# An expert combine in a 24-unit feed-forward pipeline: scaling and addition two units after the mixing, in mid-unit, and gathers at one group per unit

## The chip, the cores and the metric

One Trainium2 (trn2) chip, one of its cores. The metric is device time in microseconds of one execution of the whole program.

## The reference, cut to what matters

The program is an audio tower of two layers on 4 sequences of 750 positions with 256 features: a smoothing filter and a projection, attention, a feed-forward layer with a dense and a sparse path, a second attention with a window of 128, and a feed-forward layer in 8-bit integers. The change lies in the first feed-forward layer:

```python
dense_out  = h1 + rmsnorm(silu(h1 @ w1) * (h1 @ w3) @ w2, ff_norm_w)     # h1: after this path's own attention
probs      = softmax(xt @ router_w);  topw, topi = top_k(probs, 2)
eo         = (silu(xt @ ew1[e]) * (xt @ ew3[e])) @ ew2[e]                # each of 8 experts
moe_out    = sum(topw[:, :, None] * sel, axis=1)                         # sel: the two chosen experts' rows
sparse_out = rmsnorm(moe_out, moe_norm_w)
h          = h + dense_out + sparse_out
```

## The kernel before, in words

The 3000 positions are 24 tiles of 125 rows; `h`, `[125, 24, 256]` in f32, stays in SBUF. `ffn_program` (from L1698) does the feed-forward layer in one block, with one instruction stream for each engine, kept in step by semaphores.

**Dense path.** It has UNITS = 24 units: 6 chunks of 4 tiles (`CT`), each against 4 slices of the hidden width (`SL`). Unit n is a *head* (two halves of the hidden slice, each 12 matmuls of 500 columns, PSUM banks 0 to 3) and a *tail* (24 matmuls of 256 columns into the chunk's two banks). TensorE's order is head(n), tail(n-1), head(n+1), tail(n). Between them, for each half: ScalarE's silu (`unit`, L2013), VectorE's product with the other half (`gate`, L2164), ScalarE's rounded copy (L2021, which waits for tail(n-1), since it overwrites what that reads), VectorE's remainder (`lows`, L2170, which tail(n) waits for). head(n+1) waits for gate(n).

Units 0 to 7 come first, then 54 tiles of expert rows (T1, U, T2, Dn), whose results go to `scratch_slot_out` in DRAM, then units 8 to 23. At units 13, 17 and 21, VectorE takes a finished chunk's variance, normalises it and adds it to `h` (`finish`, L2184 and L2151); POOL supplies the root (`root`, L2114).

**Expert combine.** It is spread over units 8 to 22, in 12 groups (`GATHERS`) of two tiles (`GT`), through a ring of five groups (`GOT`) in `c_rows`. For group g:

- POOL gathers at unit g + 7 (group 0 at unit 8 with group 1): four indirect DMAs (L2135), two for each tile. From group 5 on it first waits until `h_upd` says that group g - 5 has been added, since that frees the ring's place.
- ScalarE weighs the first row (`moe_weigh`, L2036) at the end of unit g + 10; VectorE mixes in the second (`mix`, L2194) there.
- In unit g + 11, at its end: ScalarE's squares (`moe_squares`, L2044), VectorE's `moe_variance` (L2199), POOL's `moe_root` (L2118), VectorE's `moe_finish`: it waits for the root, scales two tiles (L2210), and adds them to `h` (L2151). VectorE issues variance, the mix of the next group, and then the finish.

On POOL the order in a unit is: the chunk's root where there is one, the gathers, `moe_root`, early steps.

**Early steps.** The next attention's first 16 steps for sequence 0 are placed by hand into units 14 to 22 (`EARLY`): "h" means in mid-unit, ahead of `lows` and of the tail, "t" at the end. On VectorE ("t", 14) is the layer norm of tiles 0 to 5 (L1359 to L1369) and needs groups 0 to 2 in `h`; ("t", 15) and ("h", 16) are the low parts of its transposes (L1375); ("t", 16) and ("h", 17) are rope products (L1386); ("t", 18) is a remainder of 1500 columns (L1408). TensorE does the transposes (L1036) and the projections with them. POOL has the root of the norm at ("t", 14) and the third parts of query and key (L1306) at ("t", 17) and ("t", 19).

`additions()` replays VectorE's order of additions to `h` and yields the counts of `h_upd` that others wait for.

Of the kernel before, what the change touches and what calls it, by code (L numbers as in the profile page):

```python
# [1698 lines left out]
GATHERS = 12  # L1699
GT = NTILES // GATHERS  # L1700
GOT = 5
GATHER_AT = {8: range(0, 2), **{n: range(n - 7, n - 6) for n in range(9, 19)}}
MOE_AT = {n: n - 10 for n in range(10, 22)}
XB = 6
EARLY = {"pe": {("t", 15): (1, 2), ("h", 16): (3,), ("t", 16): (4, 5, 6, 7), ("h", 17): (10, 11, 12, 13)},
# [39 lines left out]
def ffn_program(nc, keep, io, h, ident, routing, scratch, cleared, s, early, dw_raw):  # L1745

    with ExitStack() as stack:
# [56 lines left out]
        def additions():  # L1804

            done, chunks, groups = 0, {}, {}
            for c in range(PRE):
                done += CT
                chunks[c] = done
            for n in range(PRE_UNITS, UNITS):  # L1810
                if n % SL == 1 and n > PRE_UNITS + SL:
                    done += CT
                    chunks[n // SL - 1] = done
                if n - 1 in MOE_AT:
                    done += GT
                    groups[MOE_AT[n - 1]] = done
            return chunks, groups

        chunk_added, group_added = additions()

        def ring(i):

            return i % (GOT * GT)

        def ahead(name, eng, place, n):

            for k in EARLY[name].get((place, n), ()):
                early.step(name, eng, k)
# [282 lines left out]
        def _(pool):  # L2111
            def root(c):
                pool.wait_ge(s["ve"], c + 1)
                pool.tensor_tensor(rms[:, c % 2], rms[:, c % 2], half[:, 0:CT], ALU.pow).then_inc(s["rms_ok"], 1)  # L2114
# [12 lines left out]
            for n in range(PRE_UNITS, UNITS):  # L2127
                if n % SL == 1 and n > PRE_UNITS + SL:
                    root(n // SL - 1)
                for g in GATHER_AT.get(n, ()):  # L2130
                    if g >= GOT:
# [12 lines left out]
        def _(dve):  # L2144
            touched = {}

            def add_to_h(tile, src):
                if tile in touched:
                    dve.wait_ge(s["h_upd"], touched[tile])
                touched[tile] = add_to_h.done = add_to_h.done + 1  # L2150
                dve.tensor_tensor(h[:, tile, :], h[:, tile, :], src, ALU.add).then_inc(s["h_upd"], 1)  # L2151
# [9 lines left out]
            def gate(n):  # L2161
                for hc in range(2):
                    dve.wait_ge(s["silu"], 2 * n + hc + 1)
                    dve.tensor_tensor(ag[:, hc, 0:CN], ag[:, hc, 0:CN], ps[:, 2 * hc + 1, 0:CN], ALU.mult)\  # L2164
                       .then_inc(s["gated"], 1)

            def lows(n):
                for hc in range(2):
                    dve.wait_ge(s["g_hi"], 2 * n + hc + 1)
                    dve.tensor_tensor(g_lo[:, hc, 0:CN], ag[:, hc, 0:CN], g_hi[:, hc, 0:CN].bitcast(F32), ALU.subtract)\  # L2170
                       .then_inc(s["g_lo"], 1)

            def variance(c):
                dve.wait_ge(s["sq"], CT * (c + 1))
                dve.tensor_scalar(rms[:, c % 2], ss[:, c % 2], 1.0 / D, LN_EPS, ALU.mult, ALU.add)\
                   .then_inc(s["ve"], 1)

            def finish(c):
                dve.wait_ge(s["rms_ok"], c + 1)
                if c == 0:  # L2180
                    dve.wait_ge(s["const_in"], 32)
                for i in range(CT):
                    out = ps[:TT, 4 + 2 * (c % 2) + i // 2, (i % 2) * D:(i % 2 + 1) * D]
                    dve.scalar_tensor_tensor(out, out, rms[:, c % 2, i:i + 1], ff_w[:], ALU.mult, ALU.mult)\  # L2184
                       .then_inc(s["scaled"], 1)
                for i in range(CT):
                    out = ps[:TT, 4 + 2 * (c % 2) + i // 2, (i % 2) * D:(i % 2 + 1) * D]
                    dve.wait_ge(s["scaled"], scaled_base(c) + i + 1)
                    add_to_h(c * CT + i, out)

            def mix(g):
                for i in range(g * GT, (g + 1) * GT):
                    dve.wait_ge(s["weighted"], i + 1)
                    dve.scalar_tensor_tensor(rows[1][:, ring(i)], rows[1][:, ring(i)], chosen[:, i, 1:2],  # L2194
                                             rows[0][:, ring(i)], ALU.mult, ALU.add).then_inc(s["mixed"], 1)

            def moe_variance(g):
                dve.wait_ge(s["m_sq"], GT * (g + 1))
                dve.tensor_scalar(rms_m[:, g], ss_m[:, g], 1.0 / D, LN_EPS, ALU.mult, ALU.add).then_inc(s["m_ve"], 1)  # L2199
# [6 lines left out]
            def moe_finish(g):  # L2206
                dve.wait_ge(s["m_rms"], g + 1)
                dve.wait_ge(s["moe_in"], 16)
                for i in range(g * GT, (g + 1) * GT):
                    dve.scalar_tensor_tensor(rows[1][:, ring(i)], rows[1][:, ring(i)], rms_m[:, g, i % GT:i % GT + 1],  # L2210
                                             moe_w[:], ALU.mult, ALU.mult).then_inc(s["m_scaled"], 1)
                for i in range(g * GT, (g + 1) * GT):
                    dve.wait_ge(s["m_scaled"], i + 1)
                    add_to_h(i, rows[1][:, ring(i)])
                assert add_to_h.done == group_added[g]
# [42 lines left out]
            for n in range(PRE_UNITS, UNITS):  # L2258
                ends = n % SL == 1 and n > PRE_UNITS + SL
                gate(n)  # L2260
                if ends:
                    variance(n // SL - 1)
                ahead("dve", dve, "h", n)
                lows(n)
                if n in (PREPARE_AT, PREPARE_AT + 1):
                    early.prepare("dve", dve, n - PREPARE_AT)
                if ends:
                    finish(n // SL - 1)
                    assert add_to_h.done == chunk_added[n // SL - 1]
                if n - 1 in MOE_AT:  # L2270
                    moe_variance(MOE_AT[n - 1])
                if n in MOE_AT:
                    mix(MOE_AT[n])
                if n - 1 in MOE_AT:
                    moe_finish(MOE_AT[n - 1])
                if n == 14:
                    dve.wait_ge(s["h_upd"], group_added[NT // GT - 1])
                ahead("dve", dve, "t", n)
# [362 lines left out]
```

## Time and profile before

| What | Value |
|---|---|
| Time, median of 3 runs | 1732.98 us (1730.9 to 1740.69) |
| The profiled execution's own time | 1733.0 us |
| Its span | 1731.2 us |
| TensorE busy | 1429.5 us, 83% |
| VectorE busy | 1108.5 us, 64% |
| ScalarE busy | 704.6 us, 41% |
| GpSimd (POOL) busy | 280.8 us, 16% |
| Mean granted TensorE clock | 0.895 of full speed |

The span runs from the first to the last recorded instruction. PE is TensorE, DVE is VectorE, ACT is ScalarE, POOL is GpSimd. A group of instructions is named by line and by the tiles it writes and reads.

### The profile page before, as it was taken

How to read it: one execution, taken by the hardware profiler on the slowest of the kernel's cores; microseconds unless marked ns; L12 is line 12 of the kernel's file. 1: busy time of each engine (PE TensorE's matmuls, PEld its weight loads, DVE VectorE, ACT ScalarE, POOL GpSimd, SP SyncE). 2: the span in 40 equal slices, each digit the busy share in tenths (PEclk: the TensorE clock that was granted, in tenths of full speed). 3: DMA queues.
4: the chain of work that ended last, by engine and by line, in shares of the span. 5: the costliest groups of instructions: out<-in, count | busy, mean ns of one | idle time of the engine just before them, and what ended most of it. 6: DMA issues, size and time to landing. Idle time of an engine off the chain costs nothing. (4 is left out here: it accounts for less than half of the span.)

```text
span 1731.2 us, 27957 instructions
## 1 busy us (share of the span) xinstructions
PE 1429.5 (83%) x10126; PEld 1092.2 (63%) x10126; DVE 1108.5 (64%) x2472; ACT 704.6 (41%) x1437; POOL 280.8 (16%) x213
## 2 busy tenths in 40 slices
PE   4577877988988988888598999978777988999676
PEld 3467775665565655654486888867664666667436
DVE  5576655766776775682564443567566686867596
ACT  1123140544543544355353554434324433434385
POOL 1111123013013014100000001744102230200000
PEclk8689887989898988889799999988888999999988
DMA  4000026035026026130712333323056342340002
GB/s 136 1 1 1 1 83 156 15 108 144 24 92 169 18 78 171 52 95 17 228 51 71 102 104 98 99 66 122 21 119 210 92 147 70 108 106 6 4 1 72
DMA packets 102584, 141.04 MB, mean 81 GB/s; under 512 B 30467, under 2 KB 91372, under 8 KB 102444
## 3 DMA queue, kind: packets, MB, share of 16 engines
q1 hardware_dynamic: 85644, 120.67, 23.6%
q0 software_dynamic: 12672, 13.45, 2.9%
q10 hardware_dynamic: 4134, 5.13, 1.0%
q8 instruction: 84, 1.38, 0.3%
q14 instruction: 50, 0.41, 0.1%
HBM read 77.27 MB, written 61.27 MB: 80 GB/s over the span
## 5 line engine op out<-in xcount | busy, mean ns | idle before, releaser
L1260 ACT ACTIVATE b_probs<-b_ps 125x500 f32<-125x500 f32 (+1 forms) x352 | 188.2, 569 | 137.3 <-PE b_ps L1121 128.3
L1508 DVE TENSOR_REDUCE b_neg<-b_ps 125x1 f32<-125x500 f32 (+3 forms) x304 | 183.1, 643 | 62.8 <-PE b_ps L1086 59.9
L1081 PE MATMUL b_ps<-b_k_st,b_q_st 96*125 96x500 bf16 (+3 forms) x512 | 142.7, 344 | 23.5 <-DMA b_k_st<-scratch_stacks 15.2
L1260 ACT ACTIVATE d_probs<-d_ps 125x504 f32<-125x504 f32 (+1 forms) x176 | 100.3, 589 | 147.1 <-PE d_ps L1121 129.6
L1117 PE MATMUL b_ps<-b_q_st,b_k_st 99*125 99x500 bf16 (+3 forms) x512 | 142.8, 341 | 9.6 <-ACT b_probs L1260 9.3
L1508 DVE TENSOR_REDUCE d_neg<-d_ps 125x2 f32<-125x504 f32 (+2 forms) x176 | 115.1, 674 | 45.7 <-PE d_ps L1086 45.1
L1081 PEld LDWEIGHTS b_ps<-b_k_st,b_q_st 96*125 96x125 bf16 x512 | 66.6, 153 | 62.9 <-DVE b_neg L1508 16.0
L1140 PE MATMUL b_ps<-b_probs,b_v_ext 125*32 125x238 f32 (+6 forms) x1408 | 102.5, 407 | 0.2
L1117 PEld LDWEIGHTS b_ps<-b_q_st,b_k_st 99*125 99x125 bf16 x512 | 66.0, 148 | 53.1 <-ACT b_probs L1260 35.4
L140 PE MATMUL c_ps<-c_hd,c_dw_hi 128*128 128x500 f32 x192 | 78.6, 410 | 21.1 <-DMA c_hd<-scratch_hdT 10.9
L1081 PE MATMUL d_ps<-d_k_st,d_q_st 96*125 96x252 bf16 (+2 forms) x384 | 75.1, 287 | 21.6 <-DMA d_k_st<-scratch_stacks 15.2
L1117 PE MATMUL d_ps<-d_q_st,d_k_st 99*125 99x252 bf16 (+2 forms) x384 | 72.4, 278 | 23.9 <-ACT d_probs L1260 16.5
L2135 POOL DMA_INDIRECT c_rows<-scratch_slot_out,slot x48 | 62.2, 1297 | 169.8 <-DMA scratch_slot_out<-c_obufs 149.6
L140 PE MATMUL c_ps<-c_ew_hi,c_g_hi 128*128 x216 | 78.6, 364 | 5.3 <-DVE h L2151 3.6
L1081 PEld LDWEIGHTS d_ps<-d_k_st,d_q_st 96*125 96x125 bf16 x384 | 48.4, 147 | 47.2 <-issue 25.4
L141 PE MATMUL c_ps<-c_hd,c_dw_hi 128*128 128x500 f32 x192 | 77.3, 403 | 0.0
L142 PE MATMUL c_ps<-c_hd,c_dw_lo 128*128 128x500 f32 x192 | 77.1, 402 | 0.0
L1117 PEld LDWEIGHTS d_ps<-d_q_st,d_k_st 99*125 99x125 bf16 x384 | 47.6, 142 | 46.4 <-ACT d_probs L1260 24.5
L1121 PE MATMUL b_ps<-b_mask_k,identb 125*125 125x125 bf16 (+2 forms) x304 | 75.3, 248 | 0.0
L141 PE MATMUL c_ps<-c_ew_lo,c_g_hi 128*128 x216 | 73.5, 340 | 0.0
L142 PE MATMUL c_ps<-c_ew_hi,c_g_lo 128*128 x216 | 73.5, 340 | 0.0
L1086 PE MATMUL d_ps<-d_mask_q,identb 125*125 125x504 bf16 (+1 forms) x176 | 71.0, 403 | 0.0
(381 smaller groups left out, 3828.9 us busy)
## 6 DMA issues: line engine op xcount, KB each, us to landing
scratch_stacks<-b_part SPq DMA_DIRECT2D x48, 375.0 KB, 4.3
scratch_stacks<-d_part SPq DMA_DIRECT2D x48, 375.0 KB, 3.9
b_q_st<-scratch_stacks SPq DMA_DIRECT2D x16, 562.5 KB, 5.1
b_k_st<-scratch_stacks SPq DMA_DIRECT2D x16, 562.5 KB, 7.2
d_q_st<-scratch_stacks SPq DMA_DIRECT2D x16, 562.5 KB, 4.8
d_k_st<-scratch_stacks SPq DMA_DIRECT2D x16, 562.5 KB, 6.4
c_xrows<-scratch_slots SPq DMA_DIRECT2D x54, 128.0 KB, 2.1
c_ew_raw<-in_L_ffn_ew_dram SPq DMA_DIRECT2D x24, 256.0 KB, 5.3
```

Of the source, the lines that this page charges most:

```text
L140: eng.matmul(out, lhs[0], rhs[0], start=first, stop=False)
L141: eng.matmul(out, lhs[0], rhs[1], start=False, stop=False)
L142: return eng.matmul(out, lhs[1], rhs[0], start=False, stop=last)
L1081: mm = pe.matmul(out[:, k], q_st[0:STACK, hh, i * TT:(i + 1) * TT], k_st[0:STACK, hh, k0:k0 + n], start=k == 0, stop=True, skip_group_chec ...
L1086: mm = pe.matmul(out[:, :, n - w:n], identb[:TT, :TT], mask.unsqueeze(1).to_broadcast([TT, per, w]), start=False, stop=True, skip_group_ch ...
L1117: mm = pe.matmul(out[:, e], k_st[0:ROWS, hh, j * TT:(j + 1) * TT], q_st[0:ROWS, hh, q0:q0 + n], start=e == 0, stop=True, skip_group_check= ...
L1121: mm = pe.matmul(out[:, :, 0:w], identb[:TT, :TT], mask_k[:, 0:w].unsqueeze(1).to_broadcast([TT, nh, w]), start=False, stop=True, skip_gro ...
L1140: mm = pe.matmul(ps[32 * e:32 * e + 32, 4 + bank, a0 - s0:a1 - s0], v_ext[:, j, g * HG + e, :], probs[:, (g * NT + j) % 2, e, a0 - q0:a1 - ...
L1260: act.activation(dst, second_out(x, unit), ACT.Exp).then_inc(c["exp"].sem, 1)
L1508: dve.tensor_reduce(dst, ps[:TT, bank, 0:per * n].rearrange("p (m n) -> p m n", n=n), AX_X, ALU.max, negate=True).then_inc(c["maxed"].sem, 1)
L2135: pool.indirect_dma_start(rows[k][:, ring(i)], None, scratch["slot_out"], bass.IndirectOffsetOnAxis(ap=slot[:, k, i:i + 1], axis=0))\
```

## The change

In three places of `ffn_program` and one constant:

```diff
-GATHER_AT = {8: range(0, 2), **{n: range(n - 7, n - 6) for n in range(9, 19)}}
+GATHER_AT = {n: range(n - 8, n - 7) for n in range(8, 20)}
...
             for n in range(PRE_UNITS, UNITS):
+                if n - 2 in MOE_AT:
+                    done += GT
+                    groups[MOE_AT[n - 2]] = done
                 if n % SL == 1 and n > PRE_UNITS + SL:
                     done += CT
                     chunks[n // SL - 1] = done
-                if n - 1 in MOE_AT:
-                    done += GT
-                    groups[MOE_AT[n - 1]] = done
...
                 gate(n)
                 if ends:
                     variance(n // SL - 1)
+                if n - 2 in MOE_AT:
+                    moe_finish(MOE_AT[n - 2])
                 ahead("dve", dve, "h", n)
                 lows(n)
...
                 if n in MOE_AT:
                     mix(MOE_AT[n])
-                if n - 1 in MOE_AT:
-                    moe_finish(MOE_AT[n - 1])
```

Group g's finish moves from the end of unit g + 11 to the middle of unit g + 12, between `gate` and `lows`; groups 0 to 11 are so finished in units 12 to 23. Group g is gathered at unit g + 8, group 0 alone at unit 8. Nothing else is added or removed: the same 48 gathers, 24 scalings, 24 additions and 12 roots.

## Rows read from the trace of the kernel before

**Rows 1.** Busy time by stretch, head to head: length, each engine (instructions), granted clock, DMA, GB/s
```profile
1081.40:1089.68 8.28, 8.28 (x50) 7.35 (x49) 2.62 (x4) 2.31 (x4) 6.76 (x6) 1.00 0.55 128
1097.96:1109.05 11.09, 8.44 (x51) 7.28 (x49) 6.12 (x14) 3.93 (x11) 7.64 (x8) 1.00 0.58 156
1109.05:1117.73 8.68, 8.55 (x48) 7.40 (x48) 5.16 (x12) 5.77 (x19) 5.52 (x5) 1.00 0.23 60
1117.73:1128.96 11.23, 8.57 (x48) 7.41 (x48) 7.91 (x21) 4.10 (x11) 7.48 (x7) 1.00 0.19 48
1128.96:1144.18 15.22, 10.42 (x56) 8.82 (x57) 10.19 (x31) 4.19 (x11) 9.38 (x8) 0.91 0.35 105
1144.18:1164.21 20.03, 16.02 (x76) 14.34 (x77) 13.95 (x30) 10.04 (x29) 9.00 (x9) 0.84 0.19 50
1164.21:1182.03 17.82, 14.72 (x74) 13.16 (x74) 11.37 (x18) 2.52 (x3) 6.74 (x5) 0.88 0.30 94
1182.03:1193.22 11.19, 8.57 (x49) 7.44 (x48) 10.01 (x19) 6.60 (x13) 4.25 (x3) 0.96 0.29 105
1193.22:1204.39 11.17, 11.16 (x48) 9.58 (x49) 7.13 (x13) 5.13 (x11) 5.92 (x5) 0.72 0.48 150
1204.39:1229.76 25.37, 25.12 (x146) 22.01 (x145) 20.27 (x43) 13.88 (x39) 6.53 (x5) 1.00 0.13 46
```
**Rows 2.** Timeline of PE: start, length, instruction, in brackets its wait and the releaser
```profile
1095.12 0.28 PE L1921 MATMUL c_ps<-c_dw_hi,c_g_hi 128*125 128x256 f32 x1
...
1109.05 0.49 PE L140 MATMUL c_ps<-c_hd,c_dw_hi 128*128 128x500 f32 x1 [2.65 <-DVE c_ag L2164]
...
1142.05 1.92 PE L1036 MATMUL d_ps<-ident,d_u 125*128 125x125 f32 x8 [4.58 <-DVE d_u L1369]
...
1161.02 0.41 PE L140 MATMUL d_ps<-d_uT_hi,d_w_hi 128*128 128x374 f32 x1 [4.00 <-DVE d_prod L1386]
...
1177.72 0.36 PE L1921 MATMUL c_ps<-c_dw_hi,c_g_hi 128*125 128x256 f32 x1 [2.70 <-DVE d_prod L1386]
...
1193.22 0.79 PE L140 MATMUL c_ps<-c_hd,c_dw_hi 128*128 128x500 f32 x1 [2.63 <-DVE c_ag L2164]
```
**Rows 3.** Timeline of DVE
```profile
1090.60 1.27 DVE L2170 TENSOR_TENSOR c_g_lo<-c_ag,c_g_hi 128x500 fp32r<-128x500 f32 x2 [2.26 <-ACT c_g_hi L2021]
...
1106.86 0.88 DVE L2210 SCALAR_TENSOR_TENSOR c_rows<-c_rows,c_rms_m,c_moe_w 125x256 f32<-125x256 f32 x2 [4.05 <-POOL c_rms_m L2118]
1107.66 0.75 DVE L2151 TENSOR_TENSOR h<-h,c_rows 125x256 f32<-125x256 f32 x2
...
1119.95 1.67 DVE L2184 SCALAR_TENSOR_TENSOR c_ps<-c_ps,c_rms,c_ff_w 125x256 f32<-125x256 f32 x4 [0.31 <-POOL c_rms L2114]
...
1135.46 0.88 DVE L2210 SCALAR_TENSOR_TENSOR c_rows<-c_rows,c_rms_m,c_moe_w 125x256 f32<-125x256 f32 x2 [2.99 <-POOL c_rms_m L2118]
...
1141.17 2.29 DVE L1369 TENSOR_SCALAR d_u<-h,d_mv,d_rstd 125x256 f32<-125x256 f32 x6 [1.44 <-POOL d_rstd L1285]
...
1171.60 0.54 DVE L1386 TENSOR_TENSOR d_prod<-d_ps,d_cos 128x376 f32<-128x376 f32 x1
...
1188.23 3.69 DVE L2210 SCALAR_TENSOR_TENSOR c_rows<-c_rows,c_rms_m,c_moe_w 125x256 f32<-125x256 f32 x2 [0.23 <-POOL c_rms_m L2118]
...
1303.21 0.54 DVE L1386 TENSOR_TENSOR d_prod<-d_ps,d_sin 128x376 f32<-128x376 f32 x1
```
**Rows 4.** Timeline of POOL
```profile
1106.09 0.73 POOL L2118 TENSOR_TENSOR c_rms_m<-c_rms_m,c_half 125x2 f32<-125x2 f32 x1
1108.72 1.28 POOL L2135 DMA_INDIRECT c_rows<-scratch_slot_out,slot  x1 [1.90 <-DVE h L2151]
...
1114.78 0.74 POOL L2118 TENSOR_TENSOR c_rms_m<-c_rms_m,c_half 125x2 f32<-125x2 f32 x1
...
1188.18 3.05 POOL L1306 TENSOR_TENSOR d_part<-d_rest,d_part 128x1500 bf16<-128x1500 f32 x1
...
1302.77 3.04 POOL L1306 TENSOR_TENSOR d_part<-d_rest,d_part 128x1500 bf16<-128x1500 f32 x1 [4.81 <-ACT d_part L1209]
```

## The prediction, made before the changed kernel was run

> **What bounds the kernel now.** I read the trace in four steps, from the whole stretch down to single waits. Call S(n) the start of head n.
>
> First the busy time from head to head [rows 1]. The first row is unit 10, which does no combine work apart from gathers: 8.28 us, TensorE busy for all of it at the full clock. That is the floor of a unit. The other rows are heads 12 to 13, 13 to 14 and so on, up to 19 to 20, and then three units together. Only the last row (25.37 us for three, 8.46 each) is near the floor. The reader should see two kinds of loss: rows where TensorE's busy time is 2 to 5 us under the length (it waited), and rows where it is busy throughout but the granted clock is below 1 (19 to 20: 11.16 busy at 0.72).
>
> Second, TensorE's timeline [rows 2]. It waited 2.65 us for the gate before head 13, 4.58 us for the early norm in unit 15, 4.00 and 2.70 us for rope products in units 16 and 17, 2.63 us for the gate before head 19. So VectorE is late, at the end of each unit.
>
> Third, VectorE's timeline [rows 3]. At 1106.86 and 1135.46 it stood 4.05 and 2.99 us waiting for the root of the combine, with nothing else allowed past it; the next gate comes after. In unit 10 it stood idle in the middle too: 2.26 us, from the end of the gate (1088.34, so S + 6.9) to 1090.60 (S + 9.2), because the rounded copy waits for the tail.
>
> Fourth, POOL [rows 4]. The root is late because four gathers stand ahead of it: the addition's end releases a gather at 1108.72, four of them take until 1114.78, root 0.74. From the start of one scaling (1106.86 [rows 3]) to the next root's end (1115.52) is 8.7 us, a closed loop: addition, gathers, root, addition. It is longer than the 8.28 us floor, and longer again where a chunk's root stands in it.
>
> **The change, part by part.** The moved finish is two scalings and two additions, 0.88 + 0.75 = 1.63 us [rows 3]. All of it lands in the 2.26 us of idle time between gate and lows: cost nothing there, 0.6 us to spare. If that cover went, tail(n) began at 1095.12 [rows 2], S + 13.7; the first lows must be done by then, so the root may come as late as S + 11.4 before TensorE notices.
>
> When does it come? Group g's variance is made at the end of unit g + 11 and its finish is now in the next unit, and gathers of unit n wait for an addition in unit n - 1's middle. The loop now has a whole unit more. POOL's own work for a unit is 6.06 + 0.74 = 6.8 us, under 8.28. In a chunk's unit it first waits for the chunk's variance (S + 7), then has the chunk's root (of twice the columns, so at most two of 0.74) and the gathers: the combine's root ends at about the next S + 7.3, with the gate. It is cost 0, with 4 us of slack. With one group fewer at unit 8, four gathers move from ahead of root 0 to behind it: it is no longer late at all. Gathers land about two units ahead of the weighing, where they were three: also 0.
>
> Now the intervals [rows 1], before and then after.
>
> - Heads 12 to 15: 11.09, 8.68 and 11.23, together 31.00. Neither root wait stands ahead of a gate any more; the chunk work at unit 13 (1.67 us of scaling [rows 3] and twice 0.75 of additions) runs inside the slack. Three floors, 24.84. **Gain 6.2.**
> - 15 to 16: 15.22. The norm in front of TensorE's transposes begins 8.7 us after gate 14; 2.99 of that is the root wait, which goes. Gate 14 itself is not what releases head 15 now; VectorE reaches it about 1.6 us before. So the norm starts at S(15) + 4.1 instead of + 8.0. From its start to the end of the rows `d_u` is 6.5 us (from 1135.46 + 1.63 = 1137.1 to 1141.17 + 2.29 = 1143.5 [rows 3]), its wait of 1.44 for POOL's root included; then gate 15 and head 16. That gives 11.5. TensorE still waits some 1 us twice. **Gain 3.7.** The clock, 0.91 in this row and low at the start of the next, should not fall.
> - 16 to 17: 20.03. Head 16 and the transposes at the full clock, 1.9 us less. The finish moves ahead of a low part that the projections wait for (+0.6), and no longer stands ahead of the rope products (-1.6): the 4.00 wait becomes 2.0. With a full clock after it, 15.9. **Gain 4.1.** If the clock falls there again, as after 4.00, it is 2.6.
> - 17 to 18: 17.82. Here the move costs: finish 5 now stands between gate 17 and the rope products of that half. These began at 1171.60, S + 7.4; TensorE's tail followed 6.12 us later. Now they begin at 6.9 + 1.63 + 0.2 = S + 8.8. **Loss 1.4**, clock dip kept: 19.2.
> - 18 to 19: 11.19. After lows 17, the chunk's 3.2 us, variance and mix, gate 18 starts at S + 6.1 instead of S + 10.5, since finish 6 (3.69 us) is behind it. The floor. **Gain 2.9.**
> - 19 to 20: 11.17, all busy at clock 0.72. That followed the 2.63 us wait, which goes; the floor. **Gain 2.9.** What is not shown is whether the clock stays up; below, a stall like that at 1109.05 did not make it fall (row 13 to 14 has 1.00), so this term lies between 0 and 2.9, and I take 2.9 as the wait itself is gone.
> - 20 to 23: 25.37 to 24.84. **Gain 0.5.** Group 11's finish in unit 23 is inside the idle time; the end of the stage is unchanged, since there the last chunk bounds.
>
> One collision needs a price. POOL's L1306, 3.05 us, ran from 1188.18 beside VectorE's scaling of two tiles, which took 3.69 instead of 0.88 [rows 3, 4]: 2.8 us held. A second one follows in unit 20. After the change it meets gate 18, then finish 6. At 1302.77 the same POOL instruction ran beside rope products, which have one operand in PSUM as the gate has, and they kept their 0.54 us. So the gate is not held, and finish 6 is, ahead of lows 18; they end at about S + 12, tail at S + 13.7. Cost 0. For the same at unit 20 about 1.3 us is left. Were the gate held, it would cost 1.6. The Trainium skill's GPSIMD Engine Reference (Key points) has it that GpSimd shares its SBUF interfaces with VectorE and contends with instructions in a two-port mode or with two SBUF inputs. By that rule too both scalings are held, which speaks against putting them in front of the lows, and the gate is not.
>
> Sum: 6.2 + 3.7 + 4.1 - 1.4 + 2.9 + 2.9 + 0.5 = 18.9. The profiled execution took 1733.0 us (span 1731.2, 1.8 around it), which is also the median of the three runs. 1733.0 - 18.9 = **1714 us**. The next stage waits for a load that starts when this one ends, so it shifts whole.
>
> **The rivals.** A change under 0.5% (8.7 us) can't be told from none here.
>
> *A. The early steps eat half.* In units 15 to 17 VectorE is busy 10 to 14 us of 15 to 20, and the moved 1.63 us stands in front of low parts and products there. If each of the three units gives nothing (0 for 3.7 and 4.1, loss 1.4), and the clock dips once more in 19 to 20, the gain is 6.2 - 1.4 + 2.9 + 0.5 = 8.2: 1725 us. For it: rope waits remain. Against: the 2.99 us wait is plainly on the norm's path.
>
> *B. POOL stays the clock of the stage.* If the finish still waits for the root in each unit, because gathers of 6.06 us, roots and the two of 3.05 us fill POOL, a unit follows POOL's pace. At 8.5 to 8.7 us, as its loop shows now, only the chunk units and the norm gain: some 5 to 6 us, 1727. Against: 6.8 of work for 8.28.
>
> *C. Slower: the lows wait for the root.* Formerly a late root held the next gate, behind which TensorE had a tail and part of a head; now it holds the lows, and so the tail. It decides from S + 11.4 on. A root 2 us later than that in each of the 12 units is 24 us of new waits against 18.9 gained: 1738. It would need gathers of over 2 us each, where four take 6.06 [rows 4].
>
> *D. The change is not in effect.* That is: the finish was not what held the gates, and another wait (weighing, squares) takes its place at once: 1732. Against: both waits name POOL.
>
> **How the numbers follow.** Forecast, a gain of 12 to 22: 0.67. A 0.15, B 0.10, C 0.04, D 0.04. The range reaches up to A's end, 1725, and down by what I left out as unknown: the dip in unit 17 also gone (1.5) and the loss there not incurred (1.4), with some for the 4 us of norm: 1708. That leaves out B, C and D. Faster by over 0.5% (under 1724.3): the forecast, half or more of A, a little of B: 0.80. Within: 0.15. Slower: 0.05.
>
> **What would show it.** Right: no wait of L2210 for POOL over 1 us, scaling right behind the gate; heads 12 to 15 spaced 8.3; full clock from 19 to 20; a wait for rope products before tail 16 that is longer by 1 to 2 us; L2210 held for 3 us twice, and TensorE not waiting after it. Wrong: tails waiting for `c_g_lo`, POOL without a pause over the whole stretch, gate-to-gate of 8.7 or more, or a clock that is low in 19 to 20 though nothing was waited for.

## The result and the profile after

The changed kernel took 1712.99 us (median of 4 runs, 1706.39 to 1719.82), the kernel before 1731.94 us beside it. The ratio is 0.9895, 95% interval 0.9862 to 0.9928: 18 us, or 1.0%, faster. Measured again (e5, below) it was 0.9912, interval 0.9889 to 0.9935, 15 us. The profiled execution took 1719.82 us, its span is 1718.0 us.

The timed difference contains the whole program, and the rest of it scatters. A sharper measure is the stretch from the start of head 12 to the end of tail 23, which one profile gives exactly. I call it the stage. Before, it went from 1097.96 to 1244.99, 147.03 us; after, from 1098.72 to 1227.62, 128.90 us: **18.1 us less**, where the prediction's terms add up to 18.9. The kernel before has one profile; the changed kernel's second (e5) gives 128.84.

The stage's last part, from head 23 to the end of tail 23, needs care. TensorE waits 2.07 us there in every kernel, and the clock fell in some profiles and not in others. The kernel before, and then e3 below:

```profile
1229.76:1244.99 15.23, 13.15 (x73) 11.81 (x72) 6.05 (x12) 4.35 (x10) 0.70 (x1) 0.89 0.00 1
...
1204.12:1217.69 13.57, 11.49 (x74) 10.16 (x72) 5.84 (x12) 4.35 (x10) 0.70 (x1) 1.00 0.01 1
```

So some 1.6 us of a difference between two stages can be this alone. It doesn't touch before against after (15.2 and 15.1), but it does touch several experiments, and for these the length from head 12 to head 23 is given too: it is 131.8 us before and 113.8 after, 18.0 less.

The same stretches head to head as in [rows 1], for the changed kernel (length; each engine's busy time; granted clock, DMA share, GB/s):

```profile
1098.72:1106.99 8.27, 8.27 (x51) 7.32 (x49) 6.52 (x14) 3.90 (x10) 4.68 (x5) 1.00 0.56 155
1106.99:1115.23 8.24, 8.24 (x51) 7.32 (x49) 5.12 (x13) 5.70 (x18) 5.02 (x4) 1.00 0.21 56
1115.23:1123.47 8.24, 8.24 (x51) 7.32 (x49) 7.54 (x20) 3.90 (x10) 6.85 (x7) 1.00 0.26 59
1123.47:1134.36 10.89, 9.67 (x58) 8.13 (x57) 8.41 (x28) 4.01 (x11) 8.74 (x8) 1.00 0.52 148
1134.36:1151.03 16.67, 14.39 (x76) 12.92 (x77) 13.63 (x30) 9.93 (x29) 10.40 (x9) 0.93 0.25 62
1151.03:1170.48 19.45, 15.55 (x73) 13.73 (x73) 12.83 (x22) 2.52 (x3) 6.32 (x5) 0.79 0.28 86
1170.48:1178.73 8.25, 8.25 (x50) 7.33 (x49) 7.34 (x16) 6.59 (x12) 3.01 (x2) 1.00 0.26 96
1178.73:1186.99 8.26, 8.26 (x50) 7.33 (x49) 7.12 (x12) 5.25 (x11) 7.14 (x5) 1.00 0.68 210
1186.99:1212.52 25.53, 25.00 (x146) 21.90 (x145) 21.29 (x46) 13.73 (x38) 13.49 (x11) 1.00 0.26 78
```

The reader should see TensorE's busy time equal to the length in every row but the three with early steps (15 to 18) and the last, and in the row 17 to 18 the one length that grew clearly, 17.82 to 19.45 (the last row went from 25.37 to 25.53). VectorE's timeline shows why the others shrank; these rows answer to [rows 3]:

```profile
1105.59 0.88 DVE L2210 SCALAR_TENSOR_TENSOR c_rows<-c_rows,c_rms_m,c_moe_w 125x256 f32<-125x256 f32 x2
1106.38 0.75 DVE L2151 TENSOR_TENSOR h<-h,c_rows 125x256 f32<-125x256 f32 x2
1107.90 1.27 DVE L2170 TENSOR_TENSOR c_g_lo<-c_ag,c_g_hi 128x500 fp32r<-128x500 f32 x2 [0.77 <-ACT c_g_hi L2021]
...
1160.00 0.54 DVE L1386 TENSOR_TENSOR d_prod<-d_ps,d_cos 128x376 f32<-128x376 f32 x1
...
1176.33 1.25 DVE L2164 TENSOR_TENSOR c_ag<-c_ag,c_ps 128x500 f32<-128x500 f32 x2
1177.50 2.84 DVE L2210 SCALAR_TENSOR_TENSOR c_rows<-c_rows,c_rms_m,c_moe_w 125x256 f32<-125x256 f32 x2
...
1182.98 1.71 DVE L1408 TENSOR_TENSOR d_rest<-d_rot,d_part 128x1500 f32<-128x1500 f32 x1
...
1188.07 0.88 DVE L2210 SCALAR_TENSOR_TENSOR c_rows<-c_rows,c_rms_m,c_moe_w 125x256 f32<-125x256 f32 x2 [2.22 <-POOL c_rms_m L2118]
...
1195.75 3.69 DVE L2210 SCALAR_TENSOR_TENSOR c_rows<-c_rows,c_rms_m,c_moe_w 125x256 f32<-125x256 f32 x2 [1.83 <-POOL c_rms_m L2118]
```

The scaling at 1105.59 has no bracket: it follows the gate without a wait, and the lows behind it still have 0.77 us to spare. The finish has moved into idle time. Groups 7 and 8, at 1188.07 and 1195.75, are the only ones that still wait for their root. POOL's timeline, to set beside [rows 4]; from the second row on, these fall beside VectorE's last rows above:

```profile
1102.87 0.89 POOL L2118 TENSOR_TENSOR c_rms_m<-c_rms_m,c_half 125x2 f32<-125x2 f32 x1 [2.55 <-DVE c_rms_m L2199]
...
1176.60 3.06 POOL L1306 TENSOR_TENSOR d_part<-d_rest,d_part 128x1500 bf16<-128x1500 f32 x1
...
1183.00 2.77 POOL L2135 DMA_INDIRECT c_rows<-scratch_slot_out,slot  x1 [0.30 <-issue]
...
1194.98 0.73 POOL L2118 TENSOR_TENSOR c_rms_m<-c_rms_m,c_half 125x2 f32<-125x2 f32 x1
1195.69 3.06 POOL L1306 TENSOR_TENSOR d_part<-d_rest,d_part 128x1500 bf16<-128x1500 f32 x1
```

At 1102.87 POOL waits 2.55 us for VectorE, where VectorE had waited 4.05 us for POOL [rows 3]. Of TensorE's waits that are left, these are to be set beside [rows 2]:

```profile
1147.92 0.41 PE L140 MATMUL d_ps<-d_uT_hi,d_w_hi 128*128 128x374 f32 x1 [2.11 <-DVE d_prod L1386]
...
1161.14 0.41 PE L140 MATMUL d_ps<-d_uT_hi,d_w_hi 128*128 128x374 f32 x1 [1.86 <-DVE d_prod L1386]
...
1166.13 0.55 PE L1921 MATMUL c_ps<-c_dw_hi,c_g_hi 128*125 128x256 f32 x1 [2.04 <-DVE d_prod L1386]
...
1201.34 0.39 PE L1921 MATMUL c_ps<-c_dw_hi,c_g_hi 128*125 128x256 f32 x1 [0.53 <-DVE c_g_lo L2170]
```

### The profile page after: what moved, and what is told of

Same layout as the page of the kernel before. It is cut to its first block and busy times, and to the rows that moved or that the text cites. A ratio compares the mean times of both kernels' runs of the same rounds, so it can differ in the third digit from the quotient of the medians.

```text
span 1718.0 us, 27957 instructions
## 1 busy us (share of the span) xinstructions
PE 1429.9 (83%) x10126; PEld 1090.4 (63%) x10126; DVE 1106.8 (64%) x2472; ACT 704.1 (41%) x1437; POOL 284.3 (17%) x213
## 5 line engine op out<-in xcount | busy, mean ns | idle before, releaser
L140 PE MATMUL c_ps<-c_hd,c_dw_hi 128*128 128x500 f32 x192 | 75.9, 395 | 13.5 <-DMA c_hd<-scratch_hdT 11.2
L141 PE MATMUL c_ps<-c_hd,c_dw_hi 128*128 128x500 f32 x192 | 75.4, 393 | 0.0
```

The lines of the kernel that those rows point to most:

```text
L140: eng.matmul(out, lhs[0], rhs[0], start=first, stop=False)
L141: eng.matmul(out, lhs[0], rhs[1], start=False, stop=False)
```

## The experiments

**e1: the gathers alone.** The kernel before, with the new gathers and the finish where it was.

```diff
-GATHER_AT = {8: range(0, 2), **{n: range(n - 7, n - 6) for n in range(9, 19)}}
+GATHER_AT = {n: range(n - 8, n - 7) for n in range(8, 20)}
```

> The kernel before with the gathers of the change (one group per unit, g + 8) and the finish left at the end of unit g + 11. Theory 1 (the loop is opened by the later gathers as well as by the later finish, but at a unit's end the finish still stands ahead of the next gate): L2210's waits for POOL shrink from 3 to 4 us to under 1, heads 12 to 15 take about 26 to 27 us instead of 31.0 (24.8 after the change), the norm comes some 1.5 us later than after the change, the wait of 2.6 us before head 19 and the slow clock behind it stay. Gain over before about 10 us of the 18. Theory 2 (the gathers alone open the loop, the place of the finish is nothing): 18 us, as the whole change. Theory 3 (only the finish's place counts): 0, waits of 3 us stay.

Ratio to the kernel before 0.9958, interval 0.9935 to 0.998. Stage 139.70 us, 7.3 less than before. Three of its rows, heads 14 to 15, 15 to 16 and 19 to 20, and its scalings of groups 1 and 3:

```profile
1108.18:1117.47 9.29, 8.40 (x50) 7.28 (x48) 7.22 (x19) 3.92 (x11) 7.63 (x7) 1.00 0.22 57
1117.47:1131.58 14.11, 10.47 (x56) 8.85 (x57) 10.08 (x31) 4.19 (x11) 8.58 (x7) 0.88 0.38 112
...
1180.48:1189.78 9.30, 8.53 (x49) 7.42 (x49) 6.77 (x13) 4.79 (x11) 8.15 (x6) 1.00 0.67 193
```
```profile
1104.27 0.88 DVE L2210 SCALAR_TENSOR_TENSOR c_rows<-c_rows,c_rms_m,c_moe_w 125x256 f32<-125x256 f32 x2 [0.61 <-POOL c_rms_m L2118]
...
1122.85 0.88 DVE L2210 SCALAR_TENSOR_TENSOR c_rows<-c_rows,c_rms_m,c_moe_w 125x256 f32<-125x256 f32 x2 [1.87 <-POOL c_rms_m L2118]
```

The loop is open, as theory 1 has it: for groups 0 to 3, waits of 4.05 and three of 2.99 us have become 0.23, 0.61, 1.15 and 1.87 (two of them over the 1 us that I expected), and heads 12 to 15 take 25.8 instead of 31.0. But the finish still stands ahead of the next gate, so the wait before head 19 stays, at 2.71 us. Theories 2 (18 us) and 3 (0) fall. My figure of 10 us was too high: row 15 to 16, that of the norm, gained 1.1 us and not more, and heads 20 to 23 lost 1.0, since the root of group 8 came 0.62 us late ahead of a gate, and TensorE waited 1.24 us before head 21 instead of 0.25. Row 19 to 20 gained 1.9 (9.30 us at a clock of 1.00, against 11.17 at 0.72). Most of that is group 7's root, not the clock. In the kernel before, VectorE had:

```profile
1200.12 0.88 DVE L2210 SCALAR_TENSOR_TENSOR c_rows<-c_rows,c_rms_m,c_moe_w 125x256 f32<-125x256 f32 x2 [3.39 <-POOL c_rms_m L2118]
...
1203.22 1.25 DVE L2164 TENSOR_TENSOR c_ag<-c_ag,c_ps 128x500 f32<-128x500 f32 x2
```

A head that waits for its gate starts 0.7 to 0.8 us after the gate does (gate 1192.51, head 19 at 1193.22; in e1 gate 1188.96, head 20 at 1189.78). At that distance head 20 could not have started before 1203.9, whatever the clock; it started at 1204.39. So by this estimate the slow clock was worth at most 0.5 us of the row. In e1 the root wait in the same place is 1.87 us instead of 3.39, which is 1.5 us of the 1.9.

**e2: the finish alone.** The changed kernel with the gathers of before.

```diff
-GATHER_AT = {n: range(n - 8, n - 7) for n in range(8, 20)}
+GATHER_AT = {8: range(0, 2), **{n: range(n - 7, n - 6) for n in range(9, 19)}}
```

> The changed kernel with the gathers of before (group g at unit g + 7, two groups at unit 8). Theory 1: POOL's loop from the finish through four gathers and the root to the next finish is still closed, at 1.6 + 6.1 + 0.7 and some 0.5 of hand-over, 8.9 us; L2210 waits for POOL in most units, now in front of the lows, but those have 4 us of slack which units 15 to 17 give back; waits of the tails of 1 to 5 us in all from unit 18 on. Gain over before 13 to 17 us. Theory 2 (the gathers open the loop): the gain is under 5 us, since the roots come as late as before. Theory 3 (only the finish's place counts): 18 us and no tail that waits.

Ratio 0.9931, interval 0.9902 to 0.9959. Stage 132.01 us, 15.0 less than before, 3.1 more than the changed kernel. But its last part took 13.6 us, at the full clock; to head 23 it is 118.4 us, 13.3 less than before and 4.7 more than the changed kernel. Groups 1 and 7, and the rows of the norm:

```profile
1110.94 0.88 DVE L2210 SCALAR_TENSOR_TENSOR c_rows<-c_rows,c_rms_m,c_moe_w 125x256 f32<-125x256 f32 x2 [2.88 <-POOL c_rms_m L2118]
...
1130.37 2.03 DVE L1369 TENSOR_SCALAR d_u<-h,d_mv,d_rstd 125x256 f32<-125x256 f32 x6 [3.62 <-POOL d_rstd L1285]
...
1189.03 0.88 DVE L2210 SCALAR_TENSOR_TENSOR c_rows<-c_rows,c_rms_m,c_moe_w 125x256 f32<-125x256 f32 x2 [3.75 <-POOL c_rms_m L2118]
```

The closed loop is there, and so are its waits, up to 3.75 us. TensorE sees little of them: they stand in front of lows that have slack, and heads 12 to 15 take 25.3 us. I expected the loss at tails 18 to 20, and there is none. It is at the norm: the scaling of group 2 ahead of it waits 1.83 us, and its root (L1285) stands on POOL behind gathers that were released late, so that VectorE waits 3.62 us for it instead of 1.44. Heads 15 to 16 take 15.05 us instead of 10.89, 4.2 of the 4.7. So the finish's place is most of the gain, the later gathers give 4.7 us more, and they do it at the norm. The two edits overlap (to head 23, 7.3 + 13.3 is over 18.0).

**e3: the finish behind the early steps of its half.**

```diff
+                ahead("dve", dve, "h", n)
                 if n - 2 in MOE_AT:
                     moe_finish(MOE_AT[n - 2])
-                ahead("dve", dve, "h", n)
```

> The changed kernel with the finish in mid-unit but behind the early steps there (the low part in unit 16, the rope products in unit 17), still ahead of the lows. If the loss of the prediction in unit 17 is the 1.63 us of the finish in front of the rope products: heads 17 to 18 take 17.8 instead of 19.45 us, heads 16 to 17 lose up to 0.6 of their wait, and it is 2 us faster than the changed kernel. If TensorE's wait there has another cause: no difference in these rows.

Ratio 0.9898, interval 0.9856 to 0.994; the timing can't tell it from the changed kernel. Stage 124.37 us, 4.5 less than the changed kernel, of which 1.5 is the last part's clock; 3.0 less to head 23. Heads 16 to 17 and 17 to 18:

```profile
1128.95:1144.65 15.70, 13.15 (x76) 11.90 (x77) 13.47 (x30) 9.93 (x29) 10.40 (x9) 1.00 0.26 69
1144.65:1162.04 17.39, 14.29 (x74) 12.79 (x74) 13.00 (x23) 2.52 (x3) 6.75 (x5) 0.91 0.31 96
```

17.39 us instead of 19.45, and TensorE's wait before that unit's third projection is 0.40 us, as before the change, instead of 1.86. The finish in front of the rope products was the loss. Row 16 to 17 is 1.0 us shorter too, but not as expected: the wait for rope products there grew, from 2.11 to 2.54 us, and what fell away is a fall of the clock (1.00 instead of 0.93).

**e4: POOL's second third part at the end of unit 22.**

```diff
-         "pool": {("t", 14): (0,), ("t", 17): (9,), ("t", 19): (15,)},
+         "pool": {("t", 14): (0,), ("t", 17): (9,), ("t", 22): (15,)},
```

> The changed kernel with POOL's second L1306 (early step 15) at the end of unit 22 instead of 19, where VectorE's next instructions have an operand in PSUM. If L1306 is what holds the scaling at 1195.75 for 3.69 us: that scaling takes 0.88 us, the wait of 0.5 us before tail 20 goes, heads 21 to 22 take 8.3 instead of 9.05 us, and no other instruction of VectorE is held. Gain 0.5 to 0.8 us over the changed kernel, less than the timing can tell. If the scaling is slow for another reason (a first touch, the gathers landing), it stays at 3.7 us.

Ratio 0.9887, interval 0.9853 to 0.9922; the timing can't tell it from the changed kernel either. The scaling of group 8, and L1306 in its new place:

```profile
1190.39 0.88 DVE L2210 SCALAR_TENSOR_TENSOR c_rows<-c_rows,c_rms_m,c_moe_w 125x256 f32<-125x256 f32 x2 [1.82 <-POOL c_rms_m L2118]
```
```profile
1209.71 3.08 POOL L1306 TENSOR_TENSOR d_part<-d_rest,d_part 128x1500 bf16<-128x1500 f32 x1
```

0.88 us instead of 3.69, no wait before tail 20, heads 21 to 22 in 8.24 instead of 9.05 us; the stage took 126.61 us, 2.3 less than the changed kernel's, of which the last part's clock is 1.5 and the edit the 0.8 to head 23 that was expected. Its wait of 1.82 us for the root is unchanged, and TensorE no longer sees it: the late root alone fits into the slack of the tail, and only the late root and the hold together didn't. The longest scaling left is group 6's, which meets the first L1306.

**e5 and e6: the changed kernel again, and both edits together.**

> The changed kernel once more, unchanged, beside the next one on one chip. From the start of head 12 to the end of tail 23 it took 128.9 us before; it should again, within 1 or 2 us of the last tail's clock, and what differs in the whole time by more must come from other stages.

> The changed kernel with both edits: the finish behind the early steps of its half, and the second L1306 at the end of unit 22. If both gains add: from head 12 to the end of tail 23 3.1 us less by intervals (16 to 18) and 0.8 less (21 to 22), so some 124 us against 128.9, with the last tail's clock on top; 3 to 5 us faster than the changed kernel of the same call, ratio to the kernel before 0.986 to 0.988.

e5: 1723.52 us, stage 128.84 us, within 0.1 of the first time. e6, with the diffs of e3 and e4: 1714.51 us, ratio 0.9867, interval 0.984 to 0.9893, stage 124.92 us. It is 9.0 us faster than e5 by the medians, 3.9 by the stage and 2.4 to head 23; the 1.5 between the last two is the clock of the last part again, so at most the 2.4 is the edits' own, where both gains together were to be 3.9. Its row 16 to 17 took 17.43 us at a clock of 0.87, where e3's took 15.70 at 1.00: the same waits, one fall of the clock more.

**e7 and e8: POOL made busier.** The changed kernel with two, and with four, roots on a spare column ahead of each root of the combine.

```diff
                 if n - 1 in MOE_AT:
+                    for k in range(2 * MOE_AT[n - 1], 2 * (MOE_AT[n - 1] + 1)):
+                        if k:
+                            pool.wait_ge(s["spare"], k)
+                        pool.tensor_tensor(spare, ff_w[:, 0:GT], half[:, 0:GT], ALU.pow).then_inc(s["spare"], 1)
                     moe_root(MOE_AT[n - 1])
```

> The changed kernel with two roots of two columns more on POOL ahead of each root of the combine (their result is used by nobody), 1.5 to 2 us of POOL's time in each of 12 units. The prediction has it that POOL has 6.8 us of work for 8.28 and that the root may come as late as S + 11.4 before a tail waits: then heads 12 to 19 stay as after the change, L2210 waits for POOL in more units, and only tail 20 (which already waited 0.5) waits 2 to 4 us. If rival C's point is earlier (the finish in front of the lows has little slack): waits for c_g_lo from unit 13 on, 1 us each.

> The same with four roots more, 3 to 4 us in each unit: POOL then has 10 to 11 us of work for a unit of 8.28, so by the prediction's reckoning its slack of 4 us is used up after two or three units and the stage goes at POOL's pace: heads 12 to 15 take 1 to 3 us more than 24.75, tails 18 to 20 wait 6 to 10 us in all, and the stage is 8 to 12 us longer than after the change, still no longer than before. If POOL is not what limits at any point, nothing changes.

One execution each, 1734.2 and 1736.56 us; stages 136.27 and 142.92 us. In e7 heads 12 to 15 took 24.75 us, as after the change, and tail 20 waited 3.27 us. In e8 they took 24.7 us, and tails 19 and 20 waited as follows, with 0.75 us for tail 14 besides:

```profile
1199.76 0.39 PE L1922 MATMUL c_ps<-c_dw_hi,c_g_hi 128*125 128x256 f32 x1 [1.23 <-DVE c_g_lo L2175]
...
1213.16 0.40 PE L1922 MATMUL c_ps<-c_dw_hi,c_g_hi 128*125 128x256 f32 x1 [4.88 <-DVE c_g_lo L2175]
```

So the tails' slack is about as reckoned: in e8 each unit has 3.05 us more, so some 10 us of work on POOL, and tails 14, 19 and 20 waited 6.9 us in all. Heads 12 to 15, expected 1 to 3 us longer, were not. The stage was still 4.1 us shorter than before, but 14.0 longer than after the change, where 8 to 12 had been expected. What I had left out is the norm. In e7, then in e8, VectorE waited for its root:

```profile
1138.51 2.29 DVE L1369 TENSOR_SCALAR d_u<-h,d_mv,d_rstd 125x256 f32<-125x256 f32 x6 [4.07 <-POOL d_rstd L1285]
```
```profile
1138.20 2.29 DVE L1369 TENSOR_SCALAR d_u<-h,d_mv,d_rstd 125x256 f32<-125x256 f32 x6 [5.62 <-POOL d_rstd L1285]
```

Heads 15 to 16 took 13.70 and 18.41 us, instead of 10.89. POOL's margin there is small: in the changed kernel it stood idle for 0.69 us ahead of that root. What e7 and e8 added to its queue beyond that, TensorE paid.

## Why the prediction was right, and where it was not

- **Heads 12 to 15**, gain 6.2 forecast: 31.00 became 24.75, 6.25. e1 and e2 show that either edit alone gives most of it (5.2 and 5.7).
- **15 to 16**, 3.7: 15.22 became 10.89, 4.3. The norm started at S + 3.6, reckoned S + 4.1; TensorE's two waits of about 1 us were 0.35 and 0.21 at the transposes and 0.67 before head 16.
- **16 to 17**, 4.1: 20.03 became 16.67, 3.4. The wait for rope products was 2.11 as forecast (2.0), but the clock did fall after it, to 0.93 in that row. The gain lies between the prediction's 2.6 for that case and the 4.1 that it took.
- **17 to 18**, loss of 1.4: 17.82 became 19.45, 1.6. The cause is as forecast and e3 takes it away, but the form is not. The wait before tail 16 was to grow by 1 to 2 us, and it shrank, from 2.70 to 2.04; the delay came one step earlier, before the third projection (0.40 to 1.86). All waits of the row together grew by 0.8 us only. The other 0.8 is a lower clock (0.79 instead of 0.88), which the prediction had kept as before.
- **18 to 19 and 19 to 20**, 2.9 each: 2.9 and 2.9. The second is right by its number and wrong in its reason. The prediction took the row's length as the price of a slow clock, and the slow clock as the consequence of the 2.63 us wait. The first of these fails by the rows under e1: the row was as long as VectorE's chain of root wait (3.39 us), finish, L1408 and gate, and the clock had at most 0.5 us of it. That chain went with the finish. The second is not shown: e1 has a wait of 2.71 us in the same place, and the clock stayed at 1.00. In the kernels here without that wait the clock did not fall in this row.
- **20 to 23**, 0.5: this step failed. 25.37 became 25.53. The hold by L1306 came as forecast (3.69 us at 1195.75), and the prediction had 1.3 us to spare after it; but the root before it was itself late, and 1.3 less that wait of 1.83 us is the 0.53 that tail 20 waited. The step behind it is that of POOL's work: 6.8 us for a unit, and a root that comes with the gate. That left out the 3.05 us of each L1306 and took every gather at its usual length. POOL worked from 1175.72 to 1198.75 with no pause but the 0.2 to 0.3 us between gathers: a root, L1306, four gathers, a root, four gathers, a root, L1306; one of the gathers took 2.77 us instead of 1.21. So L2210 waited 2.22 us for group 7 and 1.83 for group 8, against the sign "no wait over 1 us". With the third part elsewhere (e4) the term becomes 0.65 (25.37 to 24.72).
- **The collision at gate 18.** The gate took its usual 1.25 us beside L1306 and the scaling behind it 2.84 instead of 0.88, as L1306 had begun 0.9 us earlier. The rule from the Trainium skill's GPSIMD Engine Reference (Key points), that contention comes with two SBUF inputs, agrees with these rows: the gate has one of its inputs in PSUM, the scaling has both tiles in SBUF.
- **The whole time.** 18.1 us in the stage against 18.9; 18 and 15 us by the two timings. From tail 23 to the span's end the profile after is 4.2 us longer than before, in code that is the same.

Rival A (early steps eat half) had its mechanism in one unit only. Rival B's loop is what e2 has; there it cost 4.7 us, through the norm. Rival C's waits, of tails for `c_g_lo`, came at tail 20 alone (0.53 us, and 3.27 in e7; the 2.07 of tail 23 was there before) until POOL's work was increased by half (e8), and even then they did not exceed the gain. Rival D fell with heads 12 to 15: no other wait took the place of the roots'.

## What to carry to other kernels

Where an engine waits at the end of a unit for a round trip through a busy queue, look for idle time that the same engine has earlier in the next unit, and compare the moved work with that idle time, not with the wait. Then list every other thing that stood between the old place and the new one: here the rope products, ahead of which the finish cost 1.6 us until it was put behind them too. A queue that has slack on average can have next to none in front of one urgent item, as POOL for the norm's root.

## What the runs showed of the hardware

- **Fixed code scatters more than the edit.** The span less the stage, where all kernels here do the same work, was 1584.2 us before, 1589.1 and 1594.7 for the changed kernel twice, 1576.1 for e4. Inside the stage, from head 23 to the end of tail 23, each of the ten profiles has the same wait of 2.07 us before the tail. In five of them (before, after, e1, e5, e8) the row's clock is 0.89 and it takes 15.1 to 15.2 us; in the other five it is 1.00 and 13.6 us. So a wait of one size, in one place, brought the fall in half of the cases. Edits of 1 to 5 us are read from the stage up to head 23, not from the total.
- **The hold seems to go the other way too.** The gather at 1183.00 took 2.77 us and began with VectorE's L1408 (1182.98, 1.71 us, two SBUF inputs). Gathers that began 0.02, 0.09, 0.15, 0.47 and 1.14 us after an L1408 took 2.77 (after), 2.71 and 2.65 (e2), 2.33 (e1) and 1.66 us (before): each ended some 1.1 us after the L1408 did. One that began 0.16 us ahead of an L1408 (1163.20, after) took its 1.21. That the one is held until the other ends fits these rows; no experiment moved L1408.
